# Third SiLU buffer, in-place rounded tokens and shifted slots in a fused two-layer kernel

### What does this kernel compute?

```python
x = _layernorm(x + _L0_attn_ref(...)); x = _layernorm(x + _L0_ffn_ref(...))
# layer 1, mixer
xn = _simple_rmsnorm(x)
u = silu(einsum('nbe,de->nbd', xn, Wu) + bu)
v = silu(einsum('nbe,de->nbd', xn, Wv) + bv)
o = u * toeplitz_causal(v, zero, pos)
x = _layernorm(x + (einsum('nbd,ed->nbe', o, Wo) + bo + x))
# layer 1, feed-forward
h = act_quant(x) @ weight_quant(w1)      # act_quant: 8-bit rounding by the row's largest magnitude
h = silu(depthwise_conv1d(h, conv_w, conv_b))
x = _layernorm(x + act_quant(h) @ weight_quant(w2))
```

### What was edited?

One SiLU buffer is added, and the pair of buffers for rounded tokens goes. The rounded tokens are written as bf16 into the first half of the float32 place that they had in X, and each tile leaves in one DMA of all eight channel groups, where it left in eight. Doubling of the residual, MAGIC addition and rounding sit in the output groups; the transposes and broadcasts of the rounding come at slots 14 to 19 of a tile where they came at 22 to 31. In the layer norm of the next tile the squares, the variance and the three parts of the RMS factor sit at later slots of their own. TensorE waits for each piece of g at its matmul and not for all of them before the first output group. The column sums of w2 move into the tail, and the scale of the hidden rows of the first tile is computed inside step 0.

```diff
...
-            xqb = [sb(s2, f"xqb{i}", [128, ST], BF16) for i in range(2)]
+            rg.append(sb(s2, "rg2", [128, ST], F32))
...
-            if n >= 2:
-                e.wait_ge(S[f"x3xo{n % 2}"], 16 * (n // 2))
-            e.scalar_tensor_tensor(xqb[n % 2][:], Xc(ch, t * ST, (t + 1) * ST), MAGIC, r1b[:], ALU.subtract,
-                                   ALU.mult).then_inc(S["x3ts"], 1)
-
-        def sync_x_out(e, t, ch):
-            n = DCH * t + ch
-            e.wait_ge(S["x3ts"], n + 1)
-            e.dma_start(xqd[:, ch * NCOL + t * ST:ch * NCOL + (t + 1) * ST], xqb[n % 2][:]).then_inc(S[f"x3xo{n % 2}"], 16)
+            a = 2 * (ch * NCOL + t * ST)
+            e.scalar_tensor_tensor(X[:].bitcast(BF16)[:, a:a + ST], Xc(ch, t * ST, (t + 1) * ST), MAGIC, r1b[:],
+                                   ALU.subtract, ALU.mult).then_inc(S["x3ts"], 1)
+
+        def sync_x_out(e, t):
+            e.wait_ge(S["x3ts"], DCH * (t + 1))
+            e.dma_start(xqd.rearrange("p (c n) -> p c n", c=DCH)[:, :, t * ST:(t + 1) * ST],
+                        X[:].bitcast(BF16).rearrange("p (c n) -> p c n", c=DCH)[:, :, 2 * t * ST:2 * t * ST + ST]
+                        ).then_inc(S[f"x3xo{t % 2}"], 16)
+
+        def x_out_count(n, k):
+
+            return 16 * len(range(k, n, 2))
...
-                            11 <= j < 28 and (j % 2 == 1 or j in (12, 16, 20)))
+                            j in (10, 11, 13, 14, 16, 25, 26, 28, 29, 31))
...
-                        n = 2 if t < 2 or 34 <= j < 39 else 0
...
-                    if t >= 3 and 15 <= j < 23:
-                        sync_x_out(e, t - 3, j - 15)
+                    if t >= 2 and j == 39:
+                        sync_x_out(e, t - 2)
...
-                    if t >= 2 and j == 29:
+                    if t >= 2 and j == 17:
...
-                    if j == 32:
-                        e.wait_ge(S["p3gd"], 32 * (t + 1))
...
+                            if oc == 0:
+                                e.wait_ge(S["p3gd"], 32 * t + 17 + kc)
...
-                    if t + 1 < NT and j == 8:
+                    if t + 1 < NT and j == 9:
                         tensor_ln_mean(e, LNE["2", t + 1])
-                    if t + 1 < NT and j == 17:
+                    if t + 1 < NT and j == 20:
                         tensor_ln_var(e, LNE["2", t + 1])
...
-                    if t >= 2 and j == 22:
-                        tensor_x_max(e, t - 2, LNE["2", t + 1] if t + 1 < NT else LNE["3", t - 2])
-                    if t >= 2 and j == 26:
-                        tensor_x_rows(e, t - 2, 0)
-                    if t >= 2 and j == 29:
-                        tensor_x_rows(e, t - 2, 1)
+                    if t >= 2 and j == 14:
+                        tensor_x_max(e, t - 2, LNE["3", t - 2])
+                    if t >= 2 and j in (16, 18):
+                        tensor_x_rows(e, t - 2, (j - 16) // 2)
...
+            if i == 28:
+                tensor_colsum(e)
...
-            if c >= 2:
-                e.wait_ge(S["p3gd"], c - 1)
+            if c >= 3:
+                e.wait_ge(S["p3gd"], c - 2)
...
-            e.activation(rg[c % 2][:], bank3(40 * t + j)[:], AF.Silu, bias=bias[:, j % 16:j % 16 + 1]
+            e.activation(rg[c % 3][:], bank3(40 * t + j)[:], AF.Silu, bias=bias[:, j % 16:j % 16 + 1]
...
-                        if j == 16:
+                        if 11 <= j < 19:
+                            scalar_ln_square(e, ev, j - 11)
+                        if j == 19:
                             scalar_ln_msq(e, ev)
-                        if j == 18:
+                        if j == 22:
                             scalar_ln_rstd(e, ev)
+                        if j == 24:
                             scalar_rms_log(e, t + 1)
+                        if j == 25:
                             scalar_rms_rest(e, t + 1)
-                    if 16 <= j < 24:
-                        scalar_double(e, t, j - 16)
+                    if 30 <= j < 38:
+                        scalar_double(e, t, j - 30)
                     if t and 24 <= j < 32:
                         scalar_ln_cast(e, LNE["3", t - 1], j - 24)
-                    if t >= 3 and 13 <= j < 21:
-                        scalar_x_magic(e, t - 3, j - 13)
-                    if t >= 2 and j in (28, 31):
-                        scalar_x_rows(e, t - 2, (j - 28) // 3)
+                    if t >= 2 and j >= 32:
+                        scalar_x_magic(e, t - 2, j - 32)
+                    if t >= 2 and j in (17, 19):
+                        scalar_x_rows(e, t - 2, (j - 17) // 2)
                     for i in PIECE[t, j]:
                         scalar_wq(e, i)
...
-            if i < 4:
-                scalar_x_magic(e, 2, 2 * i)
-                scalar_x_magic(e, 2, 2 * i + 1)
...
-                    if t == 3 and j == 0:
+                    if t == 2 and j == 21:
                         vector_x_ends(e, 0)
-                    if t >= 2 and j == 14:
+                    if t >= 2 and j == 10:
                         vector_x_max(e, t - 2)
-                    if t >= 2 and j == 24:
+                    if t >= 2 and j == 15:
                         vector_x_scale(e, t - 2)
-                    if t >= 3 and 15 <= j < 23:
-                        vector_x_round(e, t - 3, j - 15)
                     if t + 1 < NT:
                         ev = LNE["2", t + 1]
-                        if j == 18:
+                        if j == 21:
                             vector_ln_var(e, ev)
+                        if j == 23:
                             vector_rms_floor(e, t + 1)
+                        if 24 <= j:
+                            vector_ln_sub(e, ev, j - 24)
+                            vector_ln_scale(e, t + 1, j - 24)
+                        if j == 25:
                             vector_rms_ratio(e, t + 1)
-                        if 20 <= j < 28:
-                            vector_ln_sub(e, ev, j - 20)
-                            vector_ln_scale(e, t + 1, j - 20)
-                if t + 1 < NT:
-                    for ch in range(DCH):
-                        vector_xn(e, t + 1, ch)
                 for oc in range(DCH):
+                    if t + 1 < NT and oc < 4:
+                        vector_xn(e, t + 1, 2 * oc)
+                        vector_xn(e, t + 1, 2 * oc + 1)
                     G = 40 * t + 32 + oc
                     xs = Xc(oc, t * ST, (t + 1) * ST)
                     e.wait_ge(S["p3mm"], G + 1)
                     e.wait_ge(S["p3x2"], DCH * t + oc + 1)
                     e.tensor_tensor(xs, bank3(G)[:], xs, ALU.add).then_inc(S["p3oe"], 1)
+                    if t >= 2:
+                        vector_x_round(e, t - 2, oc)
                 if t:
                     vector_ln_var(e, LNE["3", t - 1])
...
-            for ch in range(DCH):
-                sync_x_out(e, 2, ch)
             p4_load(e, 1)
             for t in (3, 4):
-                for ch in range(DCH):
-                    sync_x_out(e, t, ch)
+                sync_x_out(e, t)
...
-            e.wait_ge(S["x3ts"], NT * DCH)
+            for k in range(2):
+                e.wait_ge(S[f"x3xo{k}"], x_out_count(NT, k))
...
-                if s == 0:
-                    tensor_colsum(e)
...
+                        if s == 0 and i == 6:
+                            tensor_c_max(e, 0)
+                        if s == 0 and i in (8, 10):
+                            tensor_c_rows(e, 0, (i - 8) // 2)
...
-                if s == -1:
-                    tensor_c_max(e, 0)
-                    tensor_c_rows(e, 0, 0)
-                    tensor_c_rows(e, 0, 1)
...
+                        if s == 0 and i == 7:
+                            vector_c_scale(e, 0)
...
-                    vector_c_scale(e, 0)
...
+                    if s == 0 and i == 9:
+                        scalar_c_scale(e, 0)
+                    if s == 0 and 10 <= i < 26:
+                        scalar_c_round(e, 0, i - 10)
+                    if s > 0 and i % 2 == 0 and i // 2 < RLATE:
+                        scalar_c_round(e, s, 16 - RLATE + i // 2)
+                    if s >= 0 and i == (4 if s else 12):
                         scalar_c_inv(e, s)
...
```

More of the change, by code:

```diff
@@ L1244, in tensor_ln_var @@
             which, t = LNO[ev]
-            nx = max(0, t - 3) if which == "2" else min(t, NT - 2)
+            nx = max(0, t - 2) if which == "2" else min(t, NT - 2)
             if nx:
@@ L1437, in slots @@
                         n = int((j >= 12 and j % 2 == 0, j % 3 < 2)[t]) if t < 2 else int(
-                            11 <= j < 28 and (j % 2 == 1 or j in (12, 16, 20)))
+                            j in (10, 11, 13, 14, 16, 25, 26, 28, 29, 31))
                     else:
-                        n = 2 if t < 2 or 34 <= j < 39 else 0
+                        n = 2 if t < 2 or j < 38 else 0
                     n = min(n, 128 - i)
@@ L1577, in tensor_tail @@
                 tensor_ln_var(e, LNE["3", NT - 1])
```

(61 more changed lines are left out.)

### What did one profiled run look like?

How to read it: one execution, slowest core, us unless ns; L and a number is a source line. 1 busy time by engine, 2 the same in 40 slices (tenths; PEclk the granted TensorE clock), 3 DMA queues, 4 the chain that set the end, 5 groups by cost and what they waited for, 6 DMA issues and landing times.

```text
span 1964.3 us, 29099 instructions; the slowest of 8 cores (1926.2 to 1964.3 us)
## 1 busy us (share of the span) xinstructions
PE 1503.1 (77%) x8772; PEld 825.4 (42%) x8772; DVE 1077.1 (55%) x1665; ACT 1002.2 (51%) x1621; POOL 697.6 (36%) x665
## 2 busy tenths in 40 slices
PE   0765356778888979897986876958648999999995
PEld 0544342333434534453443443424324555555552
DVE  0322217666776867655646666543875555565612
ACT  0102204577667756555865555456437365656541
POOL 1232423012232220025564544535315333526164
PEclk9876666888998989998988887978888999999997
DMA  9999796457767599775452322456230000202022
GB/s 249 146 170 181 163 195 148 90 133 188 217 201 241 166 220 226 134 138 146 125 150 75 103 77 64 97 187 175 75 113 1 19 1 1 81 6 67 4 57 80
DMA packets 120954, 241.18 MB, mean 123 GB/s; under 512 B 12288, under 2 KB 59984, under 8 KB 116576
## 3 DMA queue, kind: packets, MB, share of 16 engines
q1 hardware_dynamic: 96672, 168.03, 29.3%
q0 software_dynamic: 17552, 62.30, 18.6%
q10 hardware_dynamic: 6576, 9.00, 2.1%
HBM read 246.82 MB, written 37.87 MB: 145 GB/s over the span
## 4 chain that ended last, share of the span: by engine, by line
PE 37%; DMA 19%; DVE 14%; ACT 12%; issue 11%; POOL 4%; ACTq 1%; DVEq 1%; POOLq 0%; SPq 0%
PE p4pm L1846 11%; PE psm L919 5%; DMA sbf<-sTe_i 5%; PE psm L1554 3%; PE psm L897 3%; PE p4pm L1834 3%; PE psm L1549 3%; DMA wst<-w2T_i 2%; DVE p4acc L1941 2%; ACT p4c L2064 2%; ACT p4acc L2055 2%; DMA mtab<-mtab_i 2%; DMA xqd<-xqb 2%; PE psvar L884 2%; DMA xbin<-xpre_i 2%
## 5 line engine op out<-in xcount | busy, mean ns | idle before, releaser
L1834 PE MATMUL p4pm<-p4xq,p4w1q 128*128 128x416 bf16 (+1 forms) x1280 | 244.5, 346 | 46.6 <-DVE p4acc L1941 43.3
L687 POOL TENSOR_TENSOR tst<-tst,sbf 128x512 f32<-128x512 f32 x96 | 124.2, 1314 | 417.4 <-ACT tst L678 417.3
L1941 DVE SCALAR_TENSOR_TENSOR p4acc<-p4pm,cwm,p4acc 128x412 f32<-128x412 f32 (+1 forms) x320 | 186.5, 638 | 74.4 <-ACT p4acc L2055 74.4
L1846 PE MATMUL p4pm<-p4ch,p4w2q 128*128 128x412 f16 (+1 forms) x1280 | 226.8, 336 | 0.0
L1834 PEld LDWEIGHTS p4pm<-p4xq,p4w1q 128*128 128x128 fp8e4 x1280 | 122.8, 99 | 165.6 <-issue 83.6
L919 PE MATMUL psm<-VB,w2b 128*128 128x412 bf16 x960 | 184.7, 350 | 7.3 <-ACT VB L1116 3.8
L897 PE MATMUL psm<-xa,w2b 128*128 128x412 bf16 x960 | 182.3, 348 | 5.9 <-DVE Y L999 5.2
L1846 PEld LDWEIGHTS p4pm<-p4ch,p4w2q 128*128 128x128 fp8e4 x1280 | 123.9, 97 | 97.3
L2169 POOL TENSOR_TENSOR p4tmp<-p4c,p4s 128x824 f32<-128x824 bf16 (+1 forms) x80 | 138.6, 1757 | 72.3 <-ACT p4s L2071 53.9
L1474 POOL TENSOR_SCALAR wring<-wring,wscale 128x512 f32<-128x512 f32 x128 | 98.9, 772 | 145.7 <-DMA wring<-w2T_i 71.9
L678 ACT ACTIVATE tst<-qb 128x512 f32<-128x512 int32 x96 | 55.6, 621 | 183.4 <-DMA sbf<-sTe_i 164.7
(11 more groups left out here) (198 smaller groups left out, 2750.2 us busy)
## 6 DMA issues: line engine op xcount, KB each, us to landing
qb<-qTw_i SPq DMA_DIRECT2D x96, 256.0 KB, 5.8
sbf<-sTe_i SPq DMA_DIRECT2D x96, 256.0 KB, 6.7
xbin<-xpre_i POOLq DMA_DIRECT2D x16, 1024.0 KB, 24.7
wst<-w1T_i SPq DMA_DIRECT2D x32, 512.0 KB, 8.3
wst<-w2T_i SPq DMA_DIRECT2D x32, 512.0 KB, 8.5
wring<-w1T_i SPq DMA_DIRECT2D x64, 256.0 KB, 3.3
wring<-w2T_i SPq DMA_DIRECT2D x64, 256.0 KB, 3.3
xr<-xpre_i POOLq DMA_DIRECT2D x12, 1024.0 KB, 25.3
```

What stands on the lines that cost most here:

```text
L687: e.tensor_tensor(t, t, sbf[half_slot(j)][:], ALU.mult).then_inc(S["dqs"], 1)
L1834: mm = e.matmul(ps4[g % 4][:, 0:ow(t) + 4], w1q[:, ch * DH + hc * 128:ch * DH + (hc + 1) * 128], xq[t % 2][:, ch * TW:ch * TW + ow(t) + 4] ...
L1846: mm = e.matmul(ps4[g % 4][:, 0:ow(t)], w2q[:, hc * 1024 + oc * 128:hc * 1024 + (oc + 1) * 128], cqh[t % 2][:, hc * OW:hc * OW + ow(t)], s ...
L1941: e.scalar_tensor_tensor(a, ps4[g % 4][:, 2 * k:2 * k + ow(t)], cwm[:, hc * 3 + k:hc * 3 + k + 1], a, ALU.mult, ALU.add).then_inc(S[f"p4t{ ...
```

### What were the times without the change?

| what | value |
|---|---|
| time, median of 3 runs | 1963.08 us (1959.95 to 2075.66) |
| the profiled execution's own time | 1965.87 us |
| its span, slowest of 8 cores | 1964.3 us (1926.2 to 1964.3) |
| PE busy / DVE busy / ACT busy / POOL busy, whole span | 77% / 55% / 51% / 36% |
| stage 3, from 845 to 1358 us | PE busy 402.9 us |
| 1358 to 1400 us (42 us) | PE 25.48, DVE 30.66, ACT 21.88 us; granted clock 0.78 |
| 1400 to 1450 us (50 us) | PE 31.78, DVE 42.20, ACT 26.21 us; granted clock 0.97 |
| 1450 to 1500 us (50 us) | PE 33.99, DVE 24.74, ACT 21.45 us; granted clock 0.73 |

### Faster or slower?

Change in run time: +0.59%.

The change made the kernel 0.6% slower: the ratio of its time to that of the kernel before, in the same rounds, is 1.0059 (95% interval 1.0031 to 1.0087). The medians of all 20 runs of each are 1977.16 us and 1958.18 us. In some executions of either kernel a die's cores run some per cent longer at a lower granted clock; the ratios leave these executions out, the medians do not, so the two do not divide to the ratio. The forecast was 1918 us, from 45 us less.

The account below looks back on a forecast made before the run. The prediction took stage 3 to be bounded by gaps in TensorE's order, not any engine's total. Gains of 10, 11, 16 and 13 us sum to 50, less 5 for table switches: 45 us less, 1918 us, range 1888 to 1947 us.

Parts of the forecast that it names:

- More table switches: ScalarE around slots 22 to 25 in four tiles: four more switches per tile at 1283 ns, 20 us, 5 us on the path.
- Half of the 22.8 us that TensorE waited for g ahead of the output groups: Stage 3, before the output groups: waiting matmul by matmul and a third SiLU buffer leave half the wait, gaining 11 us.
- The wait for the scale of the rounded tokens: TensorE, nearly all in stage 3: moved to slots 14 to 18, the 31.0 us wait loses about a third, 10 us.
- Stores and rounding: VectorE: 16.3 us of single-store waits go, rounding leaves crowded u and v slots and the tail's first slots; 16 us gained.
- The entry to stage 4's step 0: Of 21.5 us without a group before step 0, column sums (6.8 us) remain, the rest runs beside groups: 13 us gained.
- The way to no gain: Output groups: ScalarE becomes the limit, delaying TensorE some 10 us in three tiles each, 1948 us; chance of within 2%: 0.36.

### Why was the forecast wrong?

The forecast was 45 us less, 1918 us; measured was 0.6% more, about 12 us. The main cause of the outcome is ScalarE's activation table. In a tile of stage 3, ScalarE computes for the next tile the layer norm's factor and then the RMS factor, with Ln and Exp; each change from SiLU to these and back is a table load in the trace. The change split this work into parts at slots 22, 24 and 25, each with a SiLU behind it, so ScalarE changed tables six times per tile where two had done, in four tiles: 32 loads of 1.283 us in place of 16. With the three parts (and VectorE's two steps of them) put back together in one slot, the kernel took 0.9933 of the time of the kernel before (0.9904 to 0.9962), where the changed one takes 1.0059 (1.0031 to 1.0087). From the first SiLU of tile 0 to the last output of tile 3 it took 377.0 us in place of 401.4 us; with two of the three parts together it took 390.4 us, half way.

This is about 25 us of the 57 us between forecast and time, 5 us of which had been allowed for. Without it the change gives 0.7%, not the 2.3% of the forecast: other terms of the sum failed too.

- **More table switches, 20 us of ScalarE, "of which I let 5 us reach the path".** This is the step that failed by most. The count and the price were right, 16 x 1.283 = 20.5 us; the share was not. All of it reached the path, and with it, by an estimate from the run with two parts together, about 3 us of hand-overs between ScalarE and VectorE: 24.4 us. The reason is where the visits stand. TensorE, ScalarE and VectorE run through the u half (the 16 groups of u) in one chain, group by SiLU by piece of the product g, and the output groups need the last piece. ScalarE gave three SiLUs in 17.4 us; the three buffers between it and VectorE, and the ring of banks between TensorE and it, hold some groups and then stop. TensorE waited 27.3 us, four times, for a SiLU at the head of the output groups. With the parts in one slot these four waits were gone. An engine that is busy 52% of the span can still be the one that sets the end of a stretch.

- **Half of the 22.8 us that TensorE waited for g ahead of the output groups, 11 us gained.** This wait became 46.7 us, 27.3 for SiLU and 19.4 for pieces of g. With one table visit the 27.3 us went and 27.6 us of short waits for g stayed, so the wait that the forecast named did not shrink even without the tables. Waiting matmul by matmul gains only what the last pieces are early, and the subtraction and scaling of the next tile's layer norm had been moved to slots 24 to 31, between them; the pieces came up to 2.1 us apart. No run moved these back, so that part of the cause is argued from the timeline. What did shrink is a wait that the forecast did not name: for a SiLU ahead of a group of v or u, 25.1 us before, 4.2 us in the changed kernel and 6.3 us with one table visit. No run tells whether the third buffer or the moved slots did that. A rival was that doubling and the products for the next tile (xn), now in the output groups, are to blame; with both at their old places the output stretches stayed at 28.7 to 32.2 us.

- **The wait for the scale of the rounded tokens, 10 us gained of 31.0 us.** The wait for the scale itself fell to 13.2 us, but the transposes ahead of it, now at slot 14, waited 26.0 us for VectorE's maximum, where they had waited 7.7 us for it, 6.3 us for a variance and 1.4 us for ScalarE. All of these waits together went from 46.4 to 39.2 us: 7.2 us of wait, most of the term, though by another way than the one given.

- **Stores and rounding, 16 us.** The waits for single stores went, and the u halves of tiles 3 and 4, which had held the rounding, fell by 16.7 us together (by 24.7 us with one table visit). But in these two halves TensorE had waited for the scale, 8.0 to 9.3 us and 8.9 to 13.2 us over the eight cores, and waits at most 2.6 and 3.9 us for it now. The rounding had stood ahead of the scale in VectorE's order, so this gain and that of the term before are at least in part the same one, counted twice; no run separates them. The output stretches of tiles 2 to 4, which took the rounding in, are 2.0 to 2.7 us longer each. With one table visit, all of stage 3 took 474.9 us in place of 496.8 us: 21.9 us less, where the terms for g, scale and rounding were 37 us. In the tail, the stretch between stage 3 and stage 4's step 0, nothing came of it: VectorE was busy 46.31 of 50 us from 1400 to 1450 us (42.20 us before), and the first group of stage 4 came 3.6 us later. The load of its tokens was issued 3.7 us later, because the store of tile 2 now stood ahead of it in SyncE's program and waited for VectorE's last rounding; no term was given for this. With the load put first the kernel took 1.0000 of the time of the kernel before (0.9972 to 1.0027), and 5.1 us less than the changed one from stage 3's start to the end.

- **The entry to stage 4's step 0, 13 us.** This step failed too. The gap closed by 24.4 us, more than forecast, and all of it was paid elsewhere. The column sums, 6.8 us of TensorE, went into the tail and lengthened it, and VectorE's four maxima, which had run in the gap, now hold the first groups of step 0 (70.4 us from its first group to its last, in place of 55.2 us). With the old entry put back, the way from the last output of stage 3 to the end of these groups took 188.2 us, against 187.6 us. Where the gap of one engine is full of another engine's work, letting the first run on brings nothing if the other is next to be waited for.

The way to no gain that the forecast gave, ScalarE too full in the output groups, named the right engine and the wrong place: it was too slow in the last slots ahead of them.

The Trainium skill, in the page "ScalarE: Activation LUTs", section "Rules for kernel authors", says to group calls by table set and to do all of one set before switching. The traces agree: taking Ln and Exp in one visit brought the 24.4 us. Section "What ACT_TABLE_LOAD costs" of that page of the Trainium skill gives 1283 ns for the load, which is what the profile shows, and adds about 1380 ns of drain, 2.66 us for a switch. Here the trace differs: the previous instruction ends at 887.31 us, the load runs from 887.33 to 888.61 and the SiLU starts at 888.62 us. A switch cost 1.3 us of ScalarE, and eight loads fewer took 11.0 us off the time of tiles 0 to 3.

What stays open: the single traces show 2.9 us of loss in the median core, the timed runs about 12 us in the slowest. In one trace each of the eight kernels traced here, the start of stage 3 lies between 834.6 and 844.1 us in the median core, although they run the same instructions up to there; so part of what varies from run to run lies there. Where the slowest core of the changed kernel loses its further 6 to 8 us on the median core was not measured.

### What carries over to other kernels?

Before splitting a chain of activations over several slots, count the table sets it crosses with the work in between. Here each further visit cost two loads of 1.283 us, and where every engine hands on to the next within a few buffers they cost that in the time, on an engine busy 52% of the span. When one wait is taken away, read what the engine behind it does just there: the gain is what is left after the next engine's queue of work. Two gains here, the 24.4 us at the entry of step 0 and the waits for single stores, were largely paid back by the groups around them. And look for work that stands in two terms of a sum at once. In SyncE's program a DMA that waited for its data held the ones behind it, 3.7 us here: when a store is merged and moved, keep it behind the load that the next stage waits for. Before one duration in the slowest core's chain is taken for a cause, compare it on the other cores: the load that opens stage 4 took 14.40 us there and 8.9 us in the median core.

### What did the runs show of the hardware that was not expected?

A table load starts 0.02 us behind the instruction ahead of it and the next instruction 0.01 us behind the load; no further cost of the switch is to be seen in the timeline. Some of VectorE's 412-column operations take 0.99 us where their neighbours of the same form take 0.58 us, and the traces show what stands beside them: GpSimd. Of the 640 products for g in the u halves of the changed kernel, all cores together, 223 take over 0.75 us; each of these overlaps a GpSimd instruction, and none of the 191 that overlap none is among them. Of the 449 that do overlap one, 226 stay short, and what decides between these is not shown. Operations that read one operand from PSUM do not show it: of 375 of them (the layer norm's subtraction and the output sums) with a GpSimd instruction beside them for more than half of their time, none is over 0.75 us. The kernel before shows the same, with 185 long ones of 640, each beside GpSimd. No run took GpSimd's work away, so this is what goes together, not a cause that was tried.
